# First layer of a dense graph network: the self product made together with the sum's product, in one accumulator

## What was changed

For every chunk (`TOGETHER` lists all eight, `APART` is empty) the separate self product, its copy out of `side_acc` and the addition of x are gone. The transposed h is saved straight into `base`, the bias is added to x in place, and at the end of the chunk TensorE makes for each slab the self product and the sum's product into one PSUM accumulator, after which `first_output` adds x with its bias. `first_output` comes at slab 5 in place of slab 9 from chunk 3 on, and `save_side` at slab 7 in place of 5; `save_side` waits for `first_output`, since it writes where x was.

```diff
--- before.py
+++ after.py
@@ -107,6 +107,11 @@
 
 
 LATE_STATS = {7: range(0, 3), 9: range(3, 6), 10: range(6, SLABS)}
+
+
+
+TOGETHER = (0, 1, 2, 3, 4, 5, 6, 7)
+APART = [i for i in range(CHUNKS) if i not in TOGETHER]
 
 
 HALF_CHUNK = range(SLABS // 2), range(SLABS // 2, SLABS)
@@ -275,6 +280,10 @@
 
         w_self, w_layer = weights(0), [weights(1), weights(2), weights(3)]
 
+        def turned_rows(i):
+
+            return base[:, chunk_cols(i)] if i in TOGETHER else o_buf[:, APART.index(i) % 2]
+
         def bias_rows(sweep):
             return weights(4 + sweep).unsqueeze(1).to_broadcast([P, SLABS, F])
 
@@ -417,12 +426,12 @@
 
             def save_turned(i):
                 act.wait_ge(turned, i + 1)
-                if i >= 2:
-                    act.wait_ge(self_product, i - 1)
-                nc.scalar.activation(o_buf[:, i % 2], work_ps[:], ACT.Copy).then_inc(turned_saved, 1)
+                if i in APART and APART.index(i) >= 2:
+                    act.wait_ge(self_product, APART.index(i) - 1)
+                nc.scalar.activation(turned_rows(i), work_ps[:], ACT.Copy).then_inc(turned_saved, 1)
 
             def save_self(i):
-                act.wait_ge(self_product, i + 1)
+                act.wait_ge(self_product, APART.index(i) + 1)
                 nc.scalar.activation(base[:, chunk_cols(i)], side_acc[:], ACT.Copy).then_inc(self_saved, 1)
 
             def save_sum(c):
@@ -461,7 +470,10 @@
                     act.wait_ge(slab_used, SLABS * (starts[c + 1] - ends_with_extra(c)))
                     if sweep == 0:
 
-                        act.wait_ge(base_ready, c + 1)
+                        if i in APART:
+                            act.wait_ge(base_ready, i + 1)
+                        else:
+                            act.wait_ge(applied_saved, c + 1)
                     else:
                         act.wait_ge(sum_ready, c + 1)
                     nc.scalar.activation(part[:, chunk_cols(i)], side_acc[:], ACT.Copy).then_inc(side_saved, 1)
@@ -488,7 +500,7 @@
                             norm_x(ln_unit(b + 1), b + 1, range(NORM_AT[u], NORM_AT[u] + 1))
                     if u == 7:
                         save_turned(b)
-                    if u == 14:
+                    if u == 14 and b in APART:
                         save_self(b)
                     if slab == SLABS * lead_ends[0] + 3:
                         save_sum(0)
@@ -505,7 +517,7 @@
                         if 22 <= slab <= 23:
                             norm_x1(1, HALF_CHUNK[slab - 22])
                     else:
-                        if slab == 5:
+                        if slab == 7:
                             save_side(c - 1)
                         if slab == 13:
                             deviation(ln1_unit(c - 1), range(SLABS))
@@ -575,24 +587,26 @@
                     dve.wait_ge(rows_loaded[i], 16)
                 slab_stats(ln_unit(i), x_raw[:, chunk_cols(i)], slabs)
 
-            def base_plus_x(i):
-                dve.wait_ge(self_saved, i + 1)
-                nc.vector.tensor_tensor(base[:, chunk_cols(i)], base[:, chunk_cols(i)], x_raw[:, chunk_cols(i)], ALU.add
-                                        ).then_inc(base_has_x, 1)
-
             def add_base_bias(i):
-                dve.wait_ge(base_has_x, i + 1)
                 if i == 0:
                     dve.wait_ge(consts_loaded, 16)
-                rows = by_slab(base[:, chunk_cols(i)])
+                if i in APART:
+                    dve.wait_ge(base_has_x, APART.index(i) + 1)
+                else:
+                    dve.wait_ge(h_ready, ln_unit(i) + 1)
+                rows = by_slab(first_base(i))
                 nc.vector.tensor_tensor(rows, rows, bias_rows(0), ALU.add).then_inc(base_ready, 1)
+
+            def first_base(i):
+
+                return x_raw[:, chunk_cols(i)] if i in TOGETHER else base[:, chunk_cols(i)]
 
             def first_output(c):
 
                 dve.wait_ge(applied, c + 1)
                 if c >= 2:
                     dve.wait_ge(x1_stored[c % 2], 16 * (c // 2))
-                nc.vector.tensor_tensor(x_buf[:, c % 2], work_ps[:], base[:, chunk_cols(c)], ALU.add
+                nc.vector.tensor_tensor(x_buf[:, c % 2], work_ps[:], first_base(c), ALU.add
                                         ).then_inc(applied_saved, 1)
 
             def split_block(blk):
@@ -678,10 +692,8 @@
                             x_stats(b + 2, range(STATS_AT[u], STATS_AT[u] + 1))
                             if u == 10:
                                 variance(ln_unit(b + 2), range(SLABS))
-                        if u == 13 and b in (3, 5):
-                            base_plus_x((b - 3) // 2)
-                        if u == 13 and b in (4, 6):
-                            add_base_bias((b - 4) // 2)
+                        if u == 13 and b >= 6:
+                            add_base_bias(b - 6)
                     if slab == PAIR * CHUNKS - 1:
                         first_output(0)
                 elif c < CHUNKS:
@@ -702,12 +714,10 @@
                             variance(ln1_unit(1), range(SLABS))
                         if slab == 21:
                             row_shift(ln1_unit(1), range(SLABS))
-                        if slab == 22:
-                            base_plus_x(2)
                         if slab == 23:
                             add_base_bias(2)
                     else:
-                        if slab == 9:
+                        if slab == 5:
                             first_output(c - 1)
                         if slab == 10:
                             x1_stats(c - 1, HALF_CHUNK[0])
@@ -716,8 +726,6 @@
                             variance(ln1_unit(c - 1), range(SLABS))
                         if slab == 13:
                             row_shift(ln1_unit(c - 1), range(SLABS))
-                        if slab == 14:
-                            base_plus_x(c)
                         if slab == 15:
                             add_base_bias(c)
                     if c == CHUNKS - 1:
@@ -782,9 +790,9 @@
 
             def self_term(i):
                 pe.wait_ge(turned_saved, i + 1)
-                if i:
-                    pe.wait_ge(self_saved, i)
-                by_weights(side_acc, o_buf[:, i % 2], w_self).then_inc(self_product, 1)
+                if APART.index(i):
+                    pe.wait_ge(self_saved, APART.index(i))
+                by_weights(side_acc, turned_rows(i), w_self).then_inc(self_product, 1)
 
             def apply_weights(c):
                 pe.wait_ge(sum_ready, c + 1)
@@ -794,7 +802,15 @@
                     pe.wait_ge(turned_saved, CHUNKS)
                 if extras_before[c + 1]:
                     pe.wait_ge(extra_saved, extras_before[c + 1])
-                by_weights(work_ps, s_buf, w_layer[chunks[c][0]]).then_inc(applied, 1)
+                if c in TOGETHER:
+                    for s in range(SLABS):
+                        nc.tensor.matmul(work_ps[:, slab_cols(s)], turned_rows(c)[:, s * P:(s + 1) * P], w_self,
+                                         start=True, stop=False)
+                        mm = nc.tensor.matmul(work_ps[:, slab_cols(s)], s_buf[:, s * P:(s + 1) * P], w_layer[0],
+                                              start=False, stop=True)
+                    mm.then_inc(applied, 1)
+                else:
+                    by_weights(work_ps, s_buf, w_layer[chunks[c][0]]).then_inc(applied, 1)
 
             def product_block(blk):
                 c = blk.chunk
@@ -818,7 +834,8 @@
                     if side_chunks(c):
                         pe.wait_ge(side_saved, side_chunks(c))
                     else:
-                        pe.wait_ge(self_saved, CHUNKS)
+
+                        pass
                 if blk.kind == EXTRA:
                     pe.wait_ge(h_ready, blk.g_needed)
                     if c > CHUNKS + 1:
@@ -841,7 +858,7 @@
                     b, u = slab // PAIR, slab % PAIR
                     if u == 2:
                         turn(b)
-                    if u == 10:
+                    if u == 10 and b in APART:
                         self_term(b)
                     if slab == SLABS * lead_ends[0] + 3:
                         apply_weights(0)
```

## The computation

```python
h = relu(layernorm(x))                                # x: 8192 x 128, adj: 8192 x 8192, all float32
x = x + h @ W_self.T + (adj @ h) @ W_neigh.T + b      # layer 0
h = relu(layernorm(x))
g = relu(adj @ (h @ W1) + b1)
x = x + relu(adj @ (g @ W2) + b2)
```

## Where the time went without the edit

| | |
|---|---|
| time, median of 3 runs | 2186.27 us (2185.5 to 2187.21) |
| profiled execution: time, span | 2185.91 us, 2184.1 us |
| TensorE, VectorE, ScalarE busy | 99%, 76%, 65% of the span |
| granted TensorE clock | 1.00 |
| DMA over the span | 600.32 MB, mean 275 GB/s |
| one ScalarE copy out of `side_acc`, 128x1024 (L426) | 1027 ns (median) |
| one VectorE addition of the bias, 128x1024 (L588) | 1219 ns (median) |
| load of one tile of two slabs | 1024 KB, 4.9 us to landing (median) |

### Profiler output for the unedited kernel

How to read it: one execution, slowest core, us unless ns; L and a number is a source line. 1 busy time by engine, 2 the same in 40 slices (tenths; PEclk the granted TensorE clock), 3 DMA queues, 4 the chain that set the end, 5 groups by cost and what they waited for, 6 DMA issues and landing times.

```text
span 2184.1 us, 27224 instructions
## 1 busy us (share of the span) xinstructions
PE 2161.3 (99%) x9792; PEld 1794.2 (82%) x9792; DVE 1664.8 (76%) x1744; ACT 1417.8 (65%) x1552; POOL 18.4 (1%) x40
## 2 busy tenths in 40 slices
PE   7999999999999999999999999999999999999999
PEld 6888888888888888888788888888888888888887
DVE  7998988686776765866878686777786777777798
ACT  7998777675665654755766565666675666656675
POOL 0000000000000000000000000000000000000000
PEclk9999999999999999999999999999999999999999
DMA  9999887686766665766877676777677767778795
GB/s 346 374 352 342 301 308 290 249 306 259 261 251 229 236 231 195 260 238 217 307 270 292 235 293 239 270 267 269 252 291 255 270 250 291 268 270 307 294 354 205
DMA packets 84834, 600.32 MB, mean 275 GB/s; under 512 B 9424, under 2 KB 9424, under 8 KB 13584
## 3 DMA queue, kind: packets, MB, share of 16 engines
q1 hardware_dynamic: 80064, 579.90, 71.6%
q0 software_dynamic: 4688, 19.34, 2.4%
HBM read 590.81 MB, written 8.39 MB: 274 GB/s over the span
## 4 chain that ended last, share of the span: by engine, by line
PE 93%; DVE 3%; ACT 2%; DMA 1%; issue 1%; SPq 0%; ACTq 0%
PE lead_acc L831 51%; PE side_acc L831 27%; PE work_ps L831 13%; DVE a_rest L602 2%; PE work_ps L779 2%; ACT a_high L445 1%; DMA a_ring<-in_adj_t 1%; PE side_acc L779 1%; DVE g_rest L606 0%; ACT h_all L407 0%; PE work_ps L772 0%; DVE stats L545 0%; DVE s_buf L628 0%; DVE mean_var L554 0%; DVE o_buf L638 0%
## 5 line engine op out<-in xcount | busy, mean ns | idle before, releaser
L602 DVE TENSOR_TENSOR a_rest<-a_ring,a_high 128x1024 fp32r<-128x1024 f32 x1104 | 1327.2, 1222 | 496.4 <-ACT a_high L445 484.8
L445 ACT ACTIVATE a_high<-a_ring 128x1024 fp32r<-128x1024 f32 x1104 | 1160.5, 1057 | 719.9 <-PE side_acc L831 596.4
L831 PE MATMUL lead_acc<-a_high,g_high 128*128 128x512 f32 x1760 | 547.3, 392 | 16.9 <-DVE g_rest L606 16.8
L831 PE MATMUL lead_acc<-a_rest,g_high 128*128 128x512 f32 x1760 | 543.1, 390 | 0.0
L831 PE MATMUL lead_acc<-a_high,g_rest 128*128 128x512 f32 x1760 | 542.6, 390 | 0.0
L831 PEld LDWEIGHTS lead_acc<-a_high,g_high 128*128 128x128 f32 x1760 | 327.7, 188 | 85.0 <-issue 17.7
L831 PEld LDWEIGHTS lead_acc<-a_rest,g_high 128*128 128x128 f32 x1760 | 330.9, 188 | 69.4
L831 PEld LDWEIGHTS lead_acc<-a_high,g_rest 128*128 128x128 f32 x1760 | 330.9, 188 | 69.1
L831 PE MATMUL side_acc<-a_high,g_high 128*128 128x512 f32 x880 | 271.7, 390 | 0.8 <-DVE g_rest L606 0.4
L831 PE MATMUL side_acc<-a_rest,g_high 128*128 128x512 f32 x880 | 271.0, 389 | 0.0
L831 PE MATMUL side_acc<-a_high,g_rest 128*128 128x512 f32 x880 | 270.8, 389 | 0.0
(11 more groups left out here) (48 smaller groups left out, 444.7 us busy)
## 6 DMA issues: line engine op xcount, KB each, us to landing
a_ring<-in_adj_t SPq DMA_DIRECT2D x552, 1024.0 KB, 4.9
x_rows<-x_buf POOLq DMA_DIRECT2D x8, 512.0 KB, 6.4
h_all<-in_adj_t POOLq DMA_DIRECT2D x4, 1024.0 KB, 5.6
part<-in_x_rows POOLq DMA_DIRECT2D x7, 512.0 KB, 9.1
out_rows<-o_buf POOLq DMA_DIRECT2D x7, 512.0 KB, 4.9
h_all<-x_rows POOLq DMA_DIRECT2D x6, 512.0 KB, 3.5
part<-in_x_rows SPq DMA_DIRECT2D x2, 256.0 KB, 3.1
out_rows<-o_buf SPq DMA_DIRECT2D x2, 256.0 KB, 2.0
```

Source lines behind the costliest of these rows:

```text
L445: nc.scalar.activation(a_high[:, u % DEPTH], slab_of(blk, u), ACT.Copy).then_inc(high_ready, 1)
L602: rest = nc.vector.tensor_tensor(a_rest[:, u % DEPTH], slab_of(blk, u), a_high[:, u % DEPTH].bitcast(F32), ALU.subtract)
L831: mm = nc.tensor.matmul(acc[:, cols(half)], w[:, g, u], a[:, u % DEPTH, cols(half)], start=opens and u == 0 and (w, a) == (g_high, a_high) ...
```

## Forecast, written ahead of the run

TensorE was taken to bound the kernel, its moved work summing to zero. From 2186.3 us, 3.5 us of new stalls less 0.7 us won back add 2.8 us: 2189 us, range 2185 to 2194.

## Timing with the edit

The kernel needs nearly the same time, 0.22% more.

| | before | after |
|---|---|---|
| time, median (20 runs each) | 2185.51 us | 2190.73 us |
| range | 2184.29 to 2187.21 | 2187.73 to 2192.26 |
| profiled execution: time, span | 2185.91, 2184.1 us | 2191.24, 2189.5 us |

The change makes the kernel slower: ratio 1.0022, with a 95% interval of 1.0015 to 1.0028. The runs also scatter more than before, over 4.5 us where they scattered over 2.9.

The account below looks back on a forecast made before the run.

Parts of the forecast that it names:

- the case called likeliest (within 0.2%): Whole kernel: the time stays the same as before, within 0.2%; chance 0.62.
- That TensorE bounds the kernel and its own work sums to zero: Eight bursts of 1.78 us move from chunk 0 to the chunk ends: 14.2 us leave, 14.2 us return.
- The term of 3.5 us of new stalls in chunk 0: Chunk 0, pairs shortened to 22.67 us: VectorE 99% loaded and loads too slow, so 3.5 us of new stalls.
- The load term: Chunk 0: 8.9 MB per pair need 23.1 us at 386 GB/s, 0.4 us too much; about 2.5 us over five or six.
- Some further stalls in the first pair: First pair of blocks of chunk 0: some stalls beyond the 2.5 us from loads, with no size of their own.
- The later chunks grow by their full 1.78 us each: Ends of the chunks after chunk 0: each takes one added burst and grows by 1.78 us.
- 0.7 us won back: TensorE's waits on VectorE after the start: of 2.9 us, 0.7 us are won back.

## Looking back

### Why the prediction was right, and what it missed

**Outcome.** The prediction put 2189 us with a range of 2185 to 2194, slower than before but most likely within 0.2%. The kernel took 2190.73 us against 2185.51, ratio 1.0022 (1.0015 to 1.0028). The direction and the main mechanism were right, and the case called likeliest (within 0.2%) is just missed by the median. The size was about half: a rise of 2.8 us was forecast and 5.2 us measured. That the forecast time lies only 1.7 us off is in part luck, since it started from a median of three runs (2186.3 us) that was 0.8 us above that of twenty.

**Main cause.** The self products are the same work for TensorE wherever they stand: 1.78 us a burst of eight. In the first chunk of the first sweep TensorE has little lead over what feeds it, the loads of the matrix and VectorE's splitting of it, so taking 14.24 us of TensorE work out of it gives back only part. In the later chunks TensorE alone sets the pace, and each burst costs its full 1.78 us. In the profiled executions 8.9 of 14.24 us came back between the first transpose and the first weight product. The opposite test agrees: with the eight self products added again to the changed kernel, in their old place, it took 2199.61 us, 8.9 us more and not 14.2 (8.2 us more between the same two points of the traces). ScalarE's copies and VectorE's additions stayed away in this test, so it measures TensorE's free time alone. This much is shown.

**That TensorE bounds the kernel and its own work sums to zero.** Right. The stretch between the weight products of chunks 0 and 1 grew by 1.78 us, and with the copy of the side accumulator moved by one slab the five stretches from chunk 2 to chunk 7 grew by 1.78 to 1.79 us. Alternating two products in one accumulator costs nothing extra. (The 16.8 us given as all of TensorE's waits on VectorE are those of one line; the others, 1.4 us, change nothing in the sum.)

**The term of 3.5 us of new stalls in chunk 0, from VectorE 99% loaded and from the loads.** The mechanism was right and the size too small: 5.35 us in the profiled execution, 5.3 by the test with the work put back. VectorE was not at 99%: it was busy for 22.06 and 22.14 us in the second and third pair, which were on time, and for 21.29 to 22.90 us (90 to 95%) in the late ones. What holds the late pairs is a chain through both: over the second to seventh pair it lay 24% on the ring's loads, 19% on VectorE's remainder and 14% on ScalarE's rounding, where before the change it lay wholly on TensorE. With an eighth of the loads taken away from the second pair on, the kernel took 2188.32 us (2.4 less); with 1.2 us per pair taken off VectorE, 2189.05 (1.7 less). But a run that left chunk 0 alone and gained TensorE nothing was 1.1 us less, so the second of these gains is hardly clear of the scatter. Both cuts together, beside the moved copy, were worth 1.5 us against the moved copy alone and gave 2186.33 us (1.0005 of before, interval 0.9996 to 1.0014). So that loads and VectorE hold chunk 0 together is what the chain shows and the medians agree with; the share of each is not shown, and they can't be told apart fully, since a slot is loaded again only once VectorE has read it. A test on ScalarE was not made.

**The load term: a pair with its chunk of x needs 23.1 us at 386 GB/s, 0.4 us too much, five or six times.** This step failed, though the sum that it went into came out on the right side. First, 386 GB/s is no ceiling. The loads of the kernel before moved 420 GB/s just ahead of the 10 us from which the 386 was read (the last two columns are DMA share and GB/s):

```profile
13.90:20.70 6.80, 6.78 (x18) 5.33 (x19) 5.27 (x7) 6.07 (x9) 0.53 (x1) 1.00 1.01 420
```

Second, the pairs that load x are not the late ones. After the change the second and third pairs load x, ran at 385 and 389 GB/s and were on time (22.68 and 22.82 us). The late ones are the fourth to seventh, at 358 to 373 GB/s with a DMA share of 0.95 to 0.97, and the last load of x is issued at 103.9 us, in the fourth. In another execution with the same code in chunk 0 the second to fifth were late. Behind the first pair 4.0, 3.7 and 0.5 us were lost in three such executions, against the 2.5 us of this term. The rate at a full share isn't one number in this kernel. The Trainium skill, in DMA: Bandwidth & Descriptors, section Specifications, gives about 358 GB/s as the HBM limit of a core; its section Bandwidth says that this is the share when both cores of a pair stream. The trace bears out the second: this core alone drew 377 GB/s over 40 us before the change.

**"Some further stalls in the first pair."** It had the most of any: it became 0.37 us shorter in place of 1.78, so it lost 1.4. It stayed at 24.7 to 25.0 us with fewer loads and with TensorE given 1.78 us more to do. TensorE isn't what sets it, therefore, nor the loads of the blocks behind it. VectorE is busy 24.37 of 25.04 us there with the statistics of two chunks beside its slabs, and waits for ScalarE for only 0.4 us; 53% of the chain that ended last in this pair are its remainders and another 20% its statistics and other small work. With the self product added again, the chain of this pair lay wholly on TensorE. That VectorE sets it is read from these rows; no run took work off VectorE in this pair.

**"The later chunks grow by their full 1.78 us each", and 0.7 us won back.** The second was right: 0.6 us were won back in the stretch between the weight products of chunks 1 and 2 (1.16 in place of 1.78), of which 0.4 us are gaps of TensorE (0.55 before, 0.16 after). The first was mis-sized: five stretches grew by 2.11 to 2.13 us. This 1.7 us was missed. Since x's buffer now feeds the output, the copy of the side accumulator has to wait for the output and went from slab 5 to 7, behind the doubled burst, where ScalarE has been held for 3.7 us by its full buffers and has work in a row before slab 8. With this copy at slab 8 each stretch lost the 0.34 us, and the kernel took 2187.85 us. The rival, VectorE's wait for the doubled burst, fell away: with it cut from 1.73 to 0.60 us the stretches stayed as they were. The plan of work on ScalarE after the burst had not been walked through slab by slab.

In numbers of the profiled executions: +5.35 (chunk 0) − 1.12 (the first transpose came sooner) + 1.7 (copy) − 0.6 (won back) = 5.3 us, of 5.4 between the spans. Why the first transpose came sooner is open. It is not only an accident of one execution, as the medians have it too: the changed kernel with the self products added again took 14.1 us more than the kernel before, where the added work, the copy and the won-back time make 15.3.

### What to carry to other kernels

Work of the engine that sets the pace isn't worth the same everywhere. In a stage where the loads or another engine are busy nearly as long, here for 90 to 97% of it, taking such work out gives back only part (8.9 of 14.2 us here), so moving it from there into a stage where that engine alone sets the pace is a loss, even when the sum of its work is unchanged. Before such a move, set each engine's busy time and the bytes of one period against the new, shorter period. When a burst on the pacing engine grows longer than its buffers can bridge, walk through what the feeding engine must do between the burst's end and the next heavy step; a copy of 1 us put there cost 0.34 us per chunk, and one slab later nothing. And before a gain of 1 or 2 us is put down to an edit, look at what an edit that does nothing in that stage gives: here 1.1 and 1.2 us.

### What the runs showed of the hardware that was not expected

- The loads of chunk 0 moved 385 GB/s at a DMA share of 0.97 in one pair and 358 GB/s at the same share in another, with the same instructions for the matrix, and 420 GB/s at 1.01 before the first pair; and three executions with the same code in chunk 0 took 140.10, 139.77 and 136.64 us for its six pairs. Why is open.
- The kernel's time scatters by more after the change: 4.5 us over 20 runs, 2.9 before, and 0.5 us over 4 runs with the self products added again, where TensorE has no gap in chunk 0. That the loads are the reason is not shown: with an eighth of them taken away the time still scattered by 4.0 us over 11 runs.
- At the start, wide matmuls ran at about half speed for some microseconds (two records in 0.85 us in place of 0.45), though the granted clock reads 1.00 there. The moment at which they sped up differed between executions, so that the first transpose stood anywhere from 19.56 to 20.49 us in kernels that are alike up to there, and at 20.73 in the kernel before. It is a difference of about 1 us between traces that no edit explains.
